# Key squares of the attention heads: folded to 64 sums with high and low parts, and summed in one pass of two-column matmuls behind two feature tiles

**Trace summary.** The page is one execution under the profiler, slowest core; times in us unless marked ns, Lnnn a source line. Parts: engine busy times, 40 slices in busy tenths (PEclk is TensorE's granted clock), DMA queues, the critical chain, the costliest instruction groups (busy, mean ns, idle before and its releaser), DMA issues.

```text
span 686.5 us, 12884 instructions
## 1 busy us (share of the span) xinstructions
PE 658.4 (96%) x4762; PEld 636.3 (93%) x4762; DVE 513.1 (75%) x1068; ACT 379.5 (55%) x648; POOL 111.4 (16%) x132
## 2 busy tenths in 40 slices
PE   8999999599999999899999999999999999999996
PEld 8999999598899998799999999999999889988996
DVE  7999999999676654878888898787746533758563
ACT  7967775775356567366555555565403242365551
POOL 1013021011143336200000000000003043123320
PEclk9999999799999999999999999999999999999998
DMA  4100002000073210211111121110017100042101
GB/s 133 29 1 1 1 1 75 0 1 1 2 232 95 76 31 1 70 32 39 49 45 36 39 54 38 46 53 30 2 36 210 46 9 1 1 123 62 47 0 38
DMA packets 32267, 30.66 MB, mean 45 GB/s; under 512 B 5057, under 2 KB 30328, under 8 KB 32227
## 3 DMA queue, kind: packets, MB, share of 16 engines
q1 hardware_dynamic: 32227, 30.13, 14.9%
HBM read 29.47 MB, written 0.65 MB: 44 GB/s over the span
## 4 chain that ended last, share of the span: by engine, by line
PE 45%; DVE 10%; issue 9%; POOL 4%; ACT 3%; DMA 1%; DVEq 0%; SPq 0%; POOLq 0%; ACTq 0%
PE g_fm L137 16%; PE g_rt L137 10%; PE g_fm L1439 4%; PE g_rt L2220 4%; PE g_rt L1454 3%; PE g_fm L2195 3%; DVE heads_phi_k_lo L1688 2%; POOL g_w_lo L116 2%; POOL ffn_w_lo L116 1%; PE g_aux L1862 1%; DVE heads_q_sum L1627 1%; DVE heads_q_half L1630 1%; DVE heads_phi_k_hi L1686 1%; DVE heads_qT_lo L116 1%; DMA ffn_raw<-in_L_ffn_Wo 1%
## 5 line engine op out<-in xcount | busy, mean ns | idle before, releaser
L798 PE MATMUL g_fm<-count_src_space,count_dst_space 125*125 125x313 bf16 x640 | 107.7, 297 | 0.3 <-DVE count_src_space L494 0.2
L116 DVE TENSOR_TENSOR ffn_hid_lo<-ffn_hid,ffn_hid_hi 128x628 fp32r<-128x628 f32 x56 | 51.3, 919 | 54.8 <-ACT ffn_hid L1367 54.8
L798 PEld LDWEIGHTS g_fm<-count_src_space,count_dst_space 125*125 125x125 bf16 x640 | 85.7, 136 | 1.4 <-DVE count_src_space L494 0.8
L491 DVE TENSOR_SCALAR count_dst_space<-count_node_no,count_dst_f 125x626 bf16<-125x626 f16 x160 | 54.4, 377 | 0.1
L798 PE MATMUL g_rt<-count_src_space,count_dst_space 125*125 125x313 bf16 x160 | 47.6, 297 | 0.0
L1367 ACT ACTIVATE ffn_hid_hi<-g_fm,g_affine 128x628 fp32r<-128x628 f32 x32 | 28.0, 875 | 30.5 <-PE g_fm L1439 26.7
L677 ACT ACTIVATE count_src_space<-count_away,count_field,count_neg_field 125x314 bf16<-125x314 f16 x70 | 39.2, 638 | 0.0
L2005 POOL MEMSET g_edges<- 128x6 f32 x1 | 0.1, 104 | 225.9 <-DVE layer_att L1739 225.9
L116 POOL TENSOR_TENSOR ffn_w_lo<-ffn_raw,ffn_w_hi 128x512 fp32r<-128x512 f32 x19 | 25.7, 1354 | 51.7 <-DVE ffn_w_hi L1196 51.7
L669 ACT ACTIVATE count_away<-count_node_no,count_neg_column 125x314 f16<-125x314 f16 x70 | 32.9, 550 | 0.3
L494 DVE TENSOR_SCALAR count_src_space<-count_node_no,count_column,count_field 125x314 bf16<-125x314 f16 x90 | 32.2, 357 | 0.0
(11 more groups left out here) (463 smaller groups left out, 1922.1 us busy)
## 6 DMA issues: line engine op xcount, KB each, us to landing
first_w<-in_L_ffn_expert_w SPq DMA_DIRECT2D x9, 256.0 KB, 4.4
ffn_raw<-in_L_ffn_expert_w SPq DMA_DIRECT2D x9, 256.0 KB, 3.0
first_w<-in_L_ffn_W SPq DMA_DIRECT2D x8, 256.0 KB, 3.7
ffn_raw<-in_L_ffn_W SPq DMA_DIRECT2D x8, 256.0 KB, 2.8
first_head_raw<-in_L_mix_Wk SPq DMA_DIRECT2D x8, 256.0 KB, 2.8
first_head_raw<-in_L_mix_Wq SPq DMA_DIRECT2D x8, 256.0 KB, 2.8
first_head_raw<-in_L_mix_Wv SPq DMA_DIRECT2D x8, 256.0 KB
first_head_raw<-in_L_mix_Wo SPq DMA_DIRECT2D x8, 256.0 KB, 2.7
```

Of the source, the lines that this page charges most:

```text
L116: return engine.tensor_tensor(lo[at], whole[at], hi[at].bitcast(F32), ALU.subtract)
L491: ins = nc.vector.tensor_scalar(hot_dst[:, i, :], node_no[:], dst_f[:, c:c + 1], None, ALU.is_equal)
L798: mm = nc.tensor.matmul(cnt[t][0:R, 0:LO], hot_dst[:, i, t * R:(t + 1) * R], hot_src[:, i, 0:LO], start=first, stop=last)
```

**Starting point.**

| what | us |
|---|---|
| median of 3 runs | 687.93 |
| the profiled execution, its own time | 688.27 |
| its span in the profile | 686.5 |
| TensorE busy in the span | 658.4 (96%) |
| VectorE busy | 513.1 (75%) |
| ScalarE busy | 379.5 (55%) |
| one head, 349.38 to 375.86 us | 26.48 |
| of that TensorE, VectorE, ScalarE busy | 26.43, 22.49, 15.53 |

**Task.**

```python
def _phi(x, proj):
    u = jnp.einsum('bshd,md->bshm', x, proj)
    sq = 0.5 * jnp.sum(jnp.square(x), axis=-1, keepdims=True)
    return jnp.exp(u - sq) * (1.0 / np.sqrt(M)) + EPS_ATT
...
q = (jnp.einsum('bsd,dhk->bshk', inputs, Wq) + bq) * scale
k = (jnp.einsum('bsd,dhk->bshk', inputs, Wk) + bk) * scale
v = jnp.einsum('bsd,dhk->bshk', inputs, Wv) + bv
phi_q = _phi(q, proj)
phi_k = _phi(k, proj)
kv = jnp.einsum('bshm,bshk->bhmk', phi_k, v)
z = jnp.einsum('bshm,bhm->bsh', phi_q, phi_k.sum(axis=1))
attn = jnp.einsum('bshm,bhmk->bshk', phi_q, kv) / z[..., None]
attn_out = jnp.einsum('bshk,hkd->bsd', attn, Wo) + bo
```

**Patch.** The keys' sums go the way of the queries'. A new function `fold_squares` holds the fold, the high part and the low part, for keys and queries alike, and `sum_squares` keeps the first addition alone. The key sums on TensorE become five fp32r matmuls of two columns, placed behind the second of the five feature tiles. On VectorE the order at the end of a head changes: fold of the keys, both halves of the low query part, the key bias, sum and fold of the queries, then the low part of the output weights, which stood first.

```diff
             def sum_squares(h, what):
 
                 dve.wait_ge(squared, h * 4 + (2 * what + 2))
-                sq, to = (k_sq, k_sum) if what == 0 else (q_sq, q_sum)
-                nc.vector.tensor_tensor(to[:], sq[:, 0], sq[:, 1], ALU.add).then_inc(summed, 1)
-                if what:
-                    dve.wait_ge(summed, h * 2 + 2)
-                    nc.vector.tensor_tensor(q_half[:], q_sum[0:HALF], q_sum[HALF:P], ALU.add).then_inc(q_sum_ready, 1)
-                    dve.wait_ge(q_sum_ready, h * 3 + 1)
-                    nc.vector.tensor_copy(q_sum_split[0:HALF], q_half[:]).then_inc(q_sum_ready, 1)
-                    dve.wait_ge(q_sum_ready, h * 3 + 2)
-                    nc.vector.tensor_tensor(q_sum_split[HALF:P], q_half[:], q_sum_split[0:HALF].bitcast(F32), ALU.subtract).then_inc(q_sum_ready, 1)
+                sq = (k_sq, q_sq)[what]
+                nc.vector.tensor_tensor(both_sums[:], sq[:, 0], sq[:, 1], ALU.add).then_inc(summed, 1)
+
+            def fold_squares(h, what):
+
+                dve.wait_ge(summed, h * 2 + (what + 1))
+                split = (k_sum, q_sum)[what]
+                nc.vector.tensor_tensor(half[:], both_sums[0:HALF], both_sums[HALF:P], ALU.add).then_inc(sums_ready, 1)
+                dve.wait_ge(sums_ready, h * 6 + (3 * what + 1))
+                nc.vector.tensor_copy(split[0:HALF], half[:]).then_inc(sums_ready, 1)
+                dve.wait_ge(sums_ready, h * 6 + (3 * what + 2))
+                nc.vector.tensor_tensor(split[HALF:P], half[:], split[0:HALF].bitcast(F32), ALU.subtract).then_inc(sums_ready, 1)
 
             def key_bias(h):
                 dve.wait_ge(aux_done, h * 2 + 1)
-                nc.vector.tensor_copy(sqk[:], aux[0:R, 0:T]).then_inc(sqk_ready, 1)
+                nc.vector.tensor_copy(sqk[:], aux[0:R, 0:Z0].rearrange("p (t a) -> p t a", a=2)[:, :, 0]).then_inc(sqk_ready, 1)
...
             sum_squares(0, 0)
+            fold_squares(0, 0)
...
             sum_squares(0, 1)
+            fold_squares(0, 1)
...
                 if not last:
-                    weights_low(h + 1, WO)
+                    fold_squares(h + 1, 0)
                     low_part(h + 1, 1, 0)
+                    low_part(h + 1, 1, 1)
                     key_bias(h + 1)
                     sum_squares(h + 1, 1)
-                    low_part(h + 1, 1, 1)
+                    fold_squares(h + 1, 1)
+                    weights_low(h + 1, WO)
...
             def head(h, last=False):
 
-                pe.wait_ge(summed, h * 2 + 1)
-                for t in range(T):
-                    mm = nc.tensor.matmul(aux[0:R, t:t + 1], k_sum[:, t * R:(t + 1) * R], minus[:, 0:1], start=True, stop=True)
-                mm.then_inc(aux_done, 1)
+                def key_squares():
+                    pe.wait_ge(sums_ready, h * 6 + 3)
+                    for t in range(T):
+                        mm = nc.tensor.matmul(aux[0:R, 2 * t:2 * t + 2], k_sum[:, t * R:(t + 1) * R], minus_all[:, 0:2], start=True, stop=True)
+                    mm.then_inc(aux_done, 1)
...
                     if t % 2 or t == T - 1:
                         mm.then_inc(uk_done, 1)
+                    if t == 1:
+                        key_squares()
                 query_features(h, 0)
```

More of the change, by code:

```diff
@@ L1559, in run_heads @@
         hb_col = g.hb_col
-        minus = a.sb("minus", [P, 1])
         minus_all, pick_first = a.sb("minus_all", [P, P], F32R), a.sb("pick_first", [P, 2], F32R)
@@ L1565, in run_heads @@
         q_sq, k_sq = a.sb("q_sq", [P, KB, NF]), a.sb("k_sq", [P, KB, NF])
-        q_sum, k_sum, q_sum_split = a.sb("q_sum", [P, NF]), a.sb("k_sum", [P, NF]), a.sb("q_sum_split", [P, NF], F32R)
-        q_half = a.sb("q_half", [HALF, NF])
+        q_sum, k_sum = a.sb("q_sum", [P, NF], F32R), a.sb("k_sum", [P, NF], F32R)
+        both_sums, half = a.sb("both_sums", [P, NF]), a.sb("half", [HALF, NF])
         exp_k, exp_q = g.xn, g.xT
@@ L1586, in run_heads @@
          summed, aux_done, sqk_ready, uk_done, uk_exp, pk_ready, pq_ready, px_done, px_hi, px_lo, kvt_done,
-         kvt_hi, kvt_lo, z_ready, q_sum_ready, kvo_done, kvo_hi, kvo_lo, out_done, rec_ready, vec, pool,
+         kvt_hi, kvt_lo, z_ready, sums_ready, kvo_done, kvo_hi, kvo_lo, out_done, rec_ready, vec, pool,
          adj_ready, adj_hi, adj_lo, agg_mm, agg_hi, restored) = (a.sem(n) for n in (
              "consts", "fm_free", "squared", "qk_lo", "summed", "aux_done", "sqk_ready", "uk_done", "uk_exp",
-             "pk_ready", "pq_ready", "px_done", "px_hi", "px_lo", "kvt_done", "kvt_hi", "kvt_lo", "z_ready", "q_sum_ready", "kvo_done", "kvo_hi",
+             "pk_ready", "pq_ready", "px_done", "px_hi", "px_lo", "kvt_done", "kvt_hi", "kvt_lo", "z_ready", "sums_ready", "kvo_done", "kvo_hi",
              "kvo_lo", "out_done", "rec_ready", "vec", "pool", "adj_ready", "adj_hi", "adj_lo", "agg_mm", "agg_hi", "restored"))
@@ L1611, in _ @@
             nc.gpsimd.memset(dinv_row[:, N:NF], 0.0).then_inc(consts, 1)
-            nc.gpsimd.memset(minus[:], -0.5).then_inc(consts, 1)
             nc.gpsimd.memset(minus_all[:].bitcast(F32), -0.5).then_inc(consts, 1)
             nc.gpsimd.memset(pick_first[:].bitcast(F32), 0.0).then_inc(consts, 1)
-            pool_eng.wait_ge(consts, 4)
+            pool_eng.wait_ge(consts, 3)
             nc.gpsimd.memset(pick_first[0:1, 0:1].bitcast(F32), 1.0).then_inc(consts, 1)
@@ L1843, in query_features @@
                         right_low=(qk_lo, h * 4 + 4), more=True)
-                pe.wait_ge(q_sum_ready, h * 3 + 3)
+                pe.wait_ge(sums_ready, h * 6 + 6)
                 for to, at in both_halves(fm[f]):
-                    mm = nc.tensor.matmul(to, minus_all[:], q_sum_split[:, at], start=False, stop=True)
+                    mm = nc.tensor.matmul(to, minus_all[:], q_sum[:, at], start=False, stop=True)
                 mm.then_inc(fm_done, 1)
@@ L1922, in _ @@
                 project(0, f, WQ)
-            pe.wait_ge(consts, 7)
+            pe.wait_ge(consts, 6)
             with pe.Fori(0, H - 1) as h:
```

**Estimate beforehand.** TensorE was taken to bound the heads, with VectorE 0.19 us ahead at the key features. A delay of 2.17 - 0.72 + 0.40 = 1.85 us, taken as 1.8 in eight heads, gave 687.93 + 14.4 = 702.3 us, range 698.0 to 705.5.

**Effect.** The kernel now needs 2.9% more time.

The changed kernel takes 707.43 us (median of 4 runs, 707.17 to 708.83) against 687.88 us before: slower, ratio 1.0289, 95% interval 1.0271 to 1.0307, or 19.5 us more. The profiled execution took 707.25 us with a span of 705.5 us.

What follows compares the result with a forecast made beforehand.

Steps and rivals of the forecast that it cites:

- 0.19 us to spare: Ahead of the key-feature product: VectorE ends their high part at 355.86 us, TensorE begins the product at 356.05.
- 2.17 us later for the fold of the keys: VectorE, ahead of the key features: half sum, cast and subtraction for the keys add 2.17 us, as for the queries.
- a wait that goes: VectorE's wait for the key sums in the kernel before, 0.72 us a head, is dropped.
- a new wait on ScalarE's copy: VectorE reaches the second low query part at 351.42 us, ScalarE's whole copy ends at 351.82: 0.40 us of waiting.
- Eight times 1.8 us: Delay of the key features on TensorE, 1.8 us a head, the first included: 14.4 us added to 687.93.
- If VectorE kept up: VectorE makes up 1.85 us before the key features; TensorE saves half of 1.15 us a head: 683.3 us; chance faster 0.05.

**Why the prediction was wrong in its range and right in its direction.**

The main cause of the outcome, as measured, is the new order of work on VectorE, together with what it does to TensorE's clock. The second half of the low query part now stands early in VectorE's queue and waits there until ScalarE has copied the second query block, and everything behind it waits too, the key features last. So they reach TensorE later: a head takes 28.37 us instead of 26.47, 1.90 us more, and TensorE stands still for 0.24 us ahead of the query sums and for 1.50 us ahead of the key features. Behind this standing still its clock falls to 1.2 GHz in four of the eight heads (a granted clock of 0.54 over 3.40 us in one of them), which costs about 1.3 us more in each of them. That is some 14.7 us from the waits and 5.3 us from the clock; 19.5 us were measured.

- *TensorE sets the pace and waits for nothing, and VectorE has 0.19 us to spare where the change acts.* Right in that the two run close there, wrong in what was to spare, which was nothing. In the kernel before, TensorE's load of the low part of the key features already waited for VectorE in each of the eight heads, up to 0.3 us (2.1 us in all), and the chain of work that ended last ran through VectorE from the key sums to that low part. With the fold of the keys added alone to the kernel before, a head became 1.44 us longer, the whole of 2.17 - 0.72. With 1.22 us of other work moved out of that stretch of the changed kernel, each head was 1.20 us shorter and the kernel took 693.8 us.
- *The key features come 2.17 us later for the fold of the keys, less 0.72 us for a wait that goes, plus 0.40 us for a new wait on ScalarE's copy: 1.85 us, taken as 1.8 us a head and 14.4 us in eight.* The size was right: 1.90 us a head, and about 1.4 in the first one. As a count of what stands in VectorE's queue the sum nearly holds too: that stretch grew by 1.73 us, with a wait of 0.29 us behind the fold. The rest of the 1.90 us lies outside the stretch and was not taken apart. But the terms are not separate costs, since the wait ends with ScalarE's copy, fold or no fold. With the fold taken out of the changed kernel, it still took 707.1 us and a head 28.37 us, as the wait grew from 0.29 to 2.60 us. The new order and the fold are each enough for most of the 1.90 us, and together they cost no more than the larger.
- *The new wait is worth 0.40 us.* The prediction did not follow through that what lies behind a wait in VectorE's queue waits too. Without the fold, ScalarE ended the second square at 354.95 us, yet VectorE added the squares only at 357.13, behind the low part that waited for the copy. The Trainium skill, "PSUM — Partial Sum Buffer", section "Engine vs sequencer instructions", says that VectorE's queue is strictly first in, first out. The trace agrees, with those 2.18 us.
- *Eight times 1.8 us is the whole loss.* Here the step failed that put the time out of the range: the sum had no term for TensorE's clock, as if it stayed at 1.00 in every head as before. It fell in four of the eight heads. That cost three times 1.32 us between the products and about 1.3 us in the last head, some 5.3 us. With six spare matmuls put into TensorE's wait, the clock stayed at 1.00 in every head, a head took 28.38 us, and the kernel 702.5 us in the median of four runs from 700.7 to 705.1. That this is so near to the 702.3 us of the sum is partly luck, with runs that far apart; the heads themselves became 5.4 us shorter in the trace. The Trainium skill, "TensorE: Matmul & The Clock Gate", section "HAM oscillation — how this bites in real kernels", tells of waits between bursts of matmuls that bring the clock down again and again; its waits are for DMA and about 3 to 5 us long. The trace agrees that waits bring the clock down, but here 1.50 us, with 0.24 us shortly before, was enough in half of the heads, and the measurement decides. The same section of the Trainium skill counts the loss as the throttled time times one half. An estimate by it for the 3.40 us at the lower clock would be 1.7 us; the heads show 1.3 us, which decides.
- *If VectorE kept up, TensorE would save half of 1.15 us in each of eight heads, and the kernel would take 683.3 us.* The saving is there, 0.55 us a head from the start of the key sums to the next product, but it is worth little by itself. With the two-column matmuls alone, in their old place and with VectorE's old order, a head was 0.13 us shorter and the kernel 0.7 us. VectorE, which had waited 0.72 us for the key sums, then waited 0.18 us for them and 0.31 us for ScalarE's squares, and TensorE's weight load then waited 0.33 us for the key features.

Two things stay open. The run with the two-column matmuls alone put back both the place of the key sums on TensorE and VectorE's order, so it does not say what each would cost without the other; in the run without the fold the new place caused no wait of its own. And no run shows why the clock fell in only about every second head, although nearly all of them had the same waits.

**What to carry to other kernels.**

On an engine that works through its queue in order, do not ask how much work is added, but which instruction in the queue waits for the latest producer, and what stands behind it. Work in front of that wait is free up to its end (2.17 us of fold cost nothing there: 707.1 us without it, 707.4 with it), and work behind it is paid in full (1.22 us moved away made a head 1.20 us shorter). An engine that is busy nearly all the time can still be held by another: read what its weight loads wait for, and the chain of work, before counting on time to spare. When a bottleneck engine gets a new wait, add the clock to the sum: here a wait of 1.74 us a head took another 5 us in all through the lower clock, and a delay of 1.44 us a head, taken in two shorter waits, did not. A saving on the busiest engine is worth only what the next engine has to spare at that place: here 0.13 us a head of 0.55.

**What the runs showed of the hardware that was not expected.**

- The clock fell behind a single wait of 1.50 us, with 0.24 us shortly before it, in every second head (0.94 over the head, 0.54 over 3.40 us that begin 0.86 us behind the wait), and it stayed at 1.00 in the heads with waits of 0.7 and 0.2 us, in the kernel before with the fold alone. In the changed kernel without the fold of the keys, with waits of 0.32 and 1.51 us, it fell in three of the seven distances between heads, not strictly in turn, and in the last head.
- Filling a wait with six matmuls a head whose result nothing reads made the kernel faster: 702.5 us against 707.4.
- A matmul of f32 operands with 128 columns shows as two records: twelve of them were 24 records and 2.60 us until the next product, 0.22 us each, and six were 12 records and 1.5 us. Five fp32r matmuls of 256 columns take 0.59 us up to the next group in the kernel before (356.05 to 356.64 us), 0.12 us each.
